# First maxima, V rows, and Q and K stacks with one load a tile, in a four-layer conditioned transformer

## The chip, the cores and the metric
The kernel runs on one core of a Trainium2 chip. The metric is the device time of one execution in microseconds (us). It was run three times before the change: 1475.84, 1484.27 and 1488.26 us, median 1484.27.

## The reference
An input x of 2 × 1024 × 256 goes through four layers, l0, l1, l2 and l3, in float32; a vector of 256 for each batch conditions the normalisations. The change touches the two layers with 16 heads of 16 channels, l1 and l3. Both have this core:

```
h = norm(x), scaled and shifted by the condition
q, k, v = h @ W + b                      # 2 x 16 heads x 1024 x 16
q, k = rotary(q), rotary(k)              # l3 only
out = softmax(q @ k.T * scale) @ v       # 1024 x 1024 for each head; l3 adds a mask
x = x + out @ Wo + bo
```

l1 divides the softmax by 16 in the end, l3 scales the scores by 1/4 ahead of it. l0 is a linear attention, l2 an attention of one head of 256 channels with an MLP, and l3 ends with an MLP.

## The kernel before, in words
Each engine has its own list of instructions, written out by hand, and semaphores order them. GpSimd (POOL) and SyncE (SP) issue the DMAs that matter here.

**Q, K and V (`pe_qkv`, `act_qkv`, `dve_qkv`, `pool_qkv`).** The 2048 tokens go through in four chunks of 512. A chunk's normalised tile is transposed on TensorE, modulated by ScalarE (line 407) and split by GpSimd into a high and a low part (line 415), so that float32 products are three products of rounded parts (lines 436 to 438). A chunk gives four pieces (Q and K, two halves of the channels each, 128 × 512). A piece too is split into high and low (`act_high`, then `dve_low` in l1 or `pool_low` in l3). It lies in one of four buffers in SBUF and is stored by SyncE to DRAM in one DMA of both parts (`sp_parts`, line 1106). The next piece may write the buffer once that store has landed (`piece_free`). V is computed in rows, four tiles of 128 tokens a chunk with six products each, into PSUM banks 2 and 3; VectorE adds the bias row and writes `Vh` (line 1084).

**Stacks (`stack`).** For each head e, GpSimd loads a stack of Q and one of K from DRAM into slot e % 4, twice: partitions 0 to 47 for the maxima and 64 to 111 for the scores. A stack has three parts, so that one product of 48 rows and some constant rows is the product high × low + low × high + high × high. Each of the four is two loads, the two stored parts (line 1024) and the repeated high part (line 1026): eight DMAs a head, and in l3 a ninth for the mask row (line 1029). One semaphore a slot counts them all. GpSimd waits ahead of them for the last score of the head that had the slot.

**Maxima (`pe_max`, `dve_max`).** For each tile g of 128 queries TensorE computes the scores against all 1024 keys (line 931), and VectorE takes their negative maximum (line 1094). The maxima run LEAD = 14 tiles ahead of the scores. The first EARLY = 6 stand between the last pieces and V rows of the last chunk and share one pair of banks; the others alternate between two pairs.

**Turn.** When a head's eight maxima are there, GpSimd splits them into high and low (`split_max`, lines 1227 and 1230), TensorE transposes them (`turn`, line 1137), ScalarE copies the row out of PSUM (line 1186), and GpSimd writes it by a DMA into two rows of the Q stack (`max_row`, line 1236), where the score product subtracts it. For head e + 1 the turn stands in TensorE's list after the fourth tile of head e.

**Scores and values (`pe_heads`, `act_heads`).** For each of the 256 tiles u of keys: the scores, transposed, in two halves (line 1130), the exponential on ScalarE (line 1206), and the weighted sum with V (line 1147), two tiles later. The maximum of tile u + 14 stands beside the score of tile u.

**GpSimd's order in the heads (`pool_heads`).** For each e: the stack of head e + 3, the split and the row of head e + 1, then in e = 1 to 4 an addition to X (line 463), and in the last heads of the layer the splitting of later weights. The last heads of a layer have no stack left to load.

**The first layer.** `dve_cond2` builds the modulations and four rows for l1 on VectorE (lines 599 to 628) and the gated weights; its copies of transposed exponentials (line 808) come after it.

## Time and profile before

| | |
|---|---|
| median of three runs | 1484.27 us |
| profiled execution | 1478.42 us |
| its span | 1476.6 us |
| mean granted clock of TensorE | 0.931 |
| TensorE, VectorE, ScalarE, GpSimd busy | 91%, 70%, 58%, 42% |
| moved by DMA | 111.11 MB |

The profiled execution's time has 1.8 us outside the span. In rows of the timeline, the name of the engine stands first: PE is TensorE, PEld its weight load, DVE VectorE, ACT ScalarE, POOL GpSimd, SPq SyncE's queue. L1137 is line 1137 of the kernel before. What stands in square brackets is the idle time of the engine before the row and what ended it. A granted clock of 1.00 is 2.4 GHz and of 0.50 1.2 GHz. A row of the table by windows has the window in us, its length, the busy us and (x) instructions of PE, PEld, DVE, ACT and POOL, then the granted clock, the DMA share and the GB/s moved. A row of the DMA issues has what was issued and how often, KB each, and the median us from issue to landing. A group of instructions has busy us in total and ns of one, then the idle time before the group.

### The profile page before, as it was taken

To read this page: it belongs to the slowest core of one execution; us is meant where nothing else is said; L and a number is where in the kernel's file an instruction comes from. 1 tells how busy PE (TensorE), PEld (TensorE's weight loads), DVE (VectorE), ACT (ScalarE), POOL (GpSimd) and SP (SyncE) were. 2 spreads that over 40 slices of the span, in tenths; PEclk is the share of its full clock that TensorE was granted. 3 is DMA by queue.
4 is the path that set the end of the run, shared out by engine and by line. 5 is a ranking of instruction groups with operands and counts; after the bars stand their busy time and mean duration, and the time that the engine had idled before them with its cause. 6 is when DMAs were issued, how large, how long until landed. Compare 5 with 4: busy or idle time off the path is not lost.

```text
span 1476.6 us, 24634 instructions
## 1 busy us (share of the span) xinstructions
PE 1347.6 (91%) x9496; PEld 801.1 (54%) x9496; DVE 1040.7 (70%) x1333; ACT 849.1 (58%) x1585; POOL 622.4 (42%) x967
## 2 busy tenths in 40 slices
PE   6977899999999998698996999989999999999898
PEld 5876733443443345565654898743434333335698
DVE  6656577997997977736553565889989989963532
ACT  3425437887886884232332662338878878856442
POOL 3544615543443534521225343837545445434120
PEclk9889967998997998899998999979999999969999
DMA  7010723543443421100000002534334434311101
GB/s 265 1 4 14 237 93 78 145 121 80 111 113 90 111 52 50 62 0 1 1 1 29 1 1 94 184 101 104 88 83 100 102 104 122 101 34 31 44 15 44
DMA packets 76279, 111.11 MB, mean 75 GB/s; under 512 B 20500, under 2 KB 49942, under 8 KB 75766
## 3 DMA queue, kind: packets, MB, share of 16 engines
q0 software_dynamic: 30944, 51.42, 14.7%
q1 hardware_dynamic: 44500, 57.29, 12.2%
q8 instruction: 77, 1.26, 0.4%
q10 hardware_dynamic: 720, 0.83, 0.2%
q14 instruction: 38, 0.31, 0.1%
HBM read 77.09 MB, written 27.66 MB: 71 GB/s over the span
## 4 chain that ended last, share of the span: by engine, by line
PE 67%; POOL 10%; DVE 9%; issue 3%; DMA 2%; ACT 2%; SPq 0%; POOLq 0%
PE PS L931 19%; PE PS L1147 17%; PE PS L436 7%; PE PS L438 7%; PE PS L437 7%; POOL arena_r L1026 4%; POOL arena_r L1024 3%; PE PS L435 3%; PE PS L1437 2%; DVE nmx L1094 1%; PE PS L1130 1%; PE PS L1137 1%; PE PS L1479 1%; POOL arena_r L1029 1%; DVE stats L310 1%
## 5 line engine op out<-in xcount | busy, mean ns | idle before, releaser
L1094 DVE TENSOR_REDUCE nmx<-PS 128x1 f32<-128x1024 f32 x512 | 624.4, 1224 | 96.5 <-PE PS L931 80.7
L1206 ACT ACTIVATE arena<-PS 128x512 f32<-128x512 f32 x1024 | 555.9, 595 | 165.2 <-PE PS L1130 165.2
L931 PE MATMUL PS<-arena_r 49*128 49x512 f32 x1024 | 401.9, 476 | 9.3 <-DVE nmx L1094 7.0
L1130 PE MATMUL PS<-arena_r 51*128 51x512 f32 x1024 | 397.8, 470 | 0.0
L1147 PE MATMUL PS<-arena,Vc 128*32 128x256 f32 x4096 | 363.2, 429 | 2.4
L931 PEld LDWEIGHTS PS<-arena_r 49*128 49x128 f32 x1024 | 165.0, 199 | 227.1 <-issue 201.5
L1024 POOL DMA_DIRECT2D arena_r<-pqk x256 | 128.8, 503 | 222.9 <-PE PS L1130 218.7
L1147 PEld LDWEIGHTS PS<-arena,Vc 128*32 128x32 f32 x4096 | 114.6, 149 | 186.7 <-ACT arena L1206 131.5
L1130 PEld LDWEIGHTS PS<-arena_r 51*128 51x128 f32 x1024 | 162.6, 196 | 10.6 <-ACT arena L1206 9.1
L1026 POOL DMA_DIRECT2D arena_r<-pqk x256 | 125.7, 491 | 1.6 <-issue 1.6
L415 POOL TENSOR_TENSOR hT_r<-hT,hT_r 128x512 fp32r<-128x512 f32 x48 | 63.2, 1322 | 140.1 <-ACT hT_r L407 139.2
L407 ACT ACTIVATE hT<-PS,ab 128x512 f32<-128x512 f32 x56 | 43.1, 777 | 91.2 <-PE PS L390 91.1
L493 DVE TENSOR_TENSOR X<-PS,X 128x512 f32<-128x512 f32 x40 | 27.3, 688 | 88.2 <-PE PS L438 67.0
L438 PE MATMUL PS<-split_r,arena_r 128*128 128x256 f32 (+1 forms) x288 | 84.9, 295 | 0.0
L1236 POOL DMA_DIRECT2D arena_r<-mrow x64 | 39.0, 610 | 102.9 <-ACT mrow L1186 102.9
L1668 DVE TENSOR_TENSOR arena_r<-arena,arena_r 128x512 fp32r<-128x512 f32 x64 | 56.7, 915 | 34.4 <-ACT arena_r L1658 34.4
L1658 ACT ACTIVATE arena<-PS,cols 128x512 f32<-128x512 f32 x64 | 45.1, 705 | 51.9 <-PE PS L438 48.1
L436 PE MATMUL PS<-split_r,arena_r 128*128 128x256 f32 x256 | 72.5, 283 | 0.0
L437 PE MATMUL PS<-wM_r,arena_r 128*128 128x256 f32 x256 | 72.4, 283 | 0.0
L390 PE MATMUL PS<-ident,xh 128*128 128x128 f32 x224 | 34.0, 297 | 40.4 <-DVE xh L354 19.0
L1553 POOL TENSOR_TENSOR arena_r<-arena,split_r 128x512 fp32r<-128x512 f32 x16 | 22.2, 1385 | 103.8 <-ACT split_r L1539 103.8
L336 POOL TENSOR_SCALAR ve<-mv 128x4 f32<-128x4 f32 x32 | 11.5, 360 | 113.4 <-DVE mv L314 75.7
(189 smaller groups left out, 2183.0 us busy)
## 6 DMA issues: line engine op xcount, KB each, us to landing
arena_r<-pqk POOLq DMA_DIRECT2D x256, 128.0 KB, 2.9
pqk<-arena_r SPq DMA_DIRECT2D x32, 512.0 KB, 3.9
arena_r<-pqk POOLq DMA_DIRECT2D x256, 64.0 KB, 2.9
od<-OE SPq DMA_DIRECT2D x64, 128.0 KB
Vc<-arena SPq DMA_DIRECT2D x64, 64.0 KB, 3.3
...
X<-in_x SPq DMA_DIRECT2D x4, 512.0 KB, 6.6
```

What stands on the lines that cost most here:

```text
L415: nc.gpsimd.tensor_tensor(hT_r[:, c % 2, 1, m, :], hT[:, c % 2, 1, m, :], hT_r[:, c % 2, 0, m, :].bitcast(F32), ALU.subtract).then_inc(S[" ...
L436: nc.tensor.matmul(out, lhs[0], rhs[0], start=start, stop=False)
L437: nc.tensor.matmul(out, lhs[0], rhs[1], start=False, stop=False)
L438: return nc.tensor.matmul(out, lhs[1], rhs[0], start=False, stop=stop)
L931: last = nc.tensor.matmul(bank(max_bank(g) + half), QS_r[0:MAX_ROWS, s, t * P:(t + 1) * P], KS_r[0:MAX_ROWS, s, half * CW:(half + 1) * CW] ...
L1024: pool.dma_start(dst[g:g + PARTS * HD, s, :], PQK[qk, e].rearrange("d s t -> (d s) t")).then_inc(S[f"stack_{s}"], 16)
L1026: pool.dma_start(dst[g + PARTS * HD:g + STACK * HD, s, :], PQK[qk, e, :, qk, :]).then_inc(S[f"stack_{s}"], 16)
L1094: nc.vector.tensor_reduce(nmx[:, g // TT % 4, g % TT:g % TT + 1], bank2(max_bank(g)), AX.X, ALU.max, negate=True).then_inc(S["max_used"], 1)
L1130: nc.tensor.matmul(bank(b), KS_r[rows_, s, t * P:(t + 1) * P], QS_r[rows_, s, half * CW:(half + 1) * CW], start=True, stop=True).then_inc( ...
L1147: last = nc.tensor.matmul(PS[32 * j:32 * j + 32, 3, 0:256], Vc[:, e % 2, :, t], PT[:, u % 4, 256 * j:256 * j + 256], start=(t == 0), stop= ...
L1206: nc.scalar.activation(PT[:, u % 4, half * CW:(half + 1) * CW], bank(item % RING), ACT.Exp, scale=HEADS[L]["scale"]).then_inc(S["ring_used ...
L1668: nc.vector.tensor_tensor(G_r[:, c % 2, 1, f, :], G[:, c % 2, 1, f, :], G_r[:, c % 2, 0, f, :].bitcast(F32), ALU.subtract).then_inc(S["gel ...
```

## The change
1. **Stacks in three parts.** The scratch in DRAM has three parts a channel instead of two. SyncE stores a piece in two DMAs, the high part as soon as ScalarE has made it, both parts when the low one is there. A stack is then one load of 48 rows: four a head instead of eight, and two mask rows in l3.
2. **Two kinds of stack.** The loads for the maxima (`max_stack`) and those for the scores (`exp_stack`) have semaphores and places of their own. The former wait for the maxima of the head that had the slot, the latter for its scores. TensorE waits for the latter at the first tile of a head.
3. **Order on GpSimd.** In `pool_heads` the split and the row of head e + 1 stand ahead of the loads, which are `exp_stack(e + 3)` and `max_stack(e + 4)`. In `pool_qkv` the first two stacks of maxima stand ahead of those of scores.
4. **V rows.** Those of chunks 0 and 1 stay where they were. Those of chunks 2 and 3, eight tiles, stand one by one ahead of the maxima 4 to 11; EARLY is 4. The bias is a seventh product of each tile, with 33 rows, of which two are not zero: the high and the low part of the bias. ScalarE copies V to `Vh` (`act_values`): chunks 0 and 1 behind the last pieces of the chunk, chunks 2 and 3 at the end of `act_qkv`. VectorE has no part in V.
5. **Constants.** VectorE makes the selector `sel` at the start (three fills and a copy) and splits the two bias rows in `dve_cond2` (four operations on 33 partitions or one).

The diff, without its unchanged lines:

```diff
@@ -60,7 +60,7 @@
 TURN = 3
-EARLY = 6
+EARLY = 4
@@ -136,10 +136,11 @@
         for i in range(LDS):
-            COUNTS[f"pqk_{i}"] = (HEADED, 16 * (NQK // 4))
+            COUNTS[f"pqk_{i}"] = (HEADED, 32 * (NQK // 4))
             COUNTS[f"max_row_{i}"] = (HEADED, 16 * (NH // LDS))
-            COUNTS[f"stack_{i}"] = (HEADED, 16 * 8 * (NH // LDS))
+            COUNTS[f"max_stack_{i}"] = COUNTS[f"exp_stack_{i}"] = (HEADED, 16 * 2 * (NH // LDS))
@@ -161,8 +162,9 @@
         wM, wM_r = sb_r("wM", [P, 8, CC * D])
+        rows, rows_r = sb_r("rows", [P, len(ROWS), D])
+        sel, sel_r = sb_r("sel", [33, P])
         cols = sb("cols", [P, NCOL])
-        rows = sb("rows", [P, len(ROWS), D])
@@ -192,6 +194,9 @@
         Q4 = NT * D
+        vbias_r = rows_r[0:33, ROW["bq0"]:ROW["bv0"] + 1, :]
@@ -252,7 +257,7 @@
         wM2 = wM[:, 4:8, :].rearrange("p a b -> p (a b)").rearrange("p (f d) -> p f d", f=FC)
-        PQK = nc.dram_tensor("pqk", (2, NH, HD, PARTS, T), F32, kind="Internal").ap()
+        PQK = nc.dram_tensor("pqk", (2, NH, HD, STACK, T), F32, kind="Internal").ap()
@@ -573,6 +578,12 @@
         def dve_cond(dve):
             nc.vector.memset(zeros8[:, :], 0.0)
+            nc.vector.memset(sel[:, :], 0.0).then_inc(S["sel"], 1)
+            dve.wait_ge(S["sel"], 1)
+            for q in (0, 32):
+                nc.vector.memset(sel[q:q + 1, :], 1.0).then_inc(S["sel"], 1)
+            dve.wait_ge(S["sel"], 3)
+            nc.vector.tensor_copy(sel_r[:, :], sel[:, :]).then_inc(S["sel"], 1)
         def dve_small(dve):
@@ -618,6 +629,12 @@
             dve.wait_ge(S["more_rows"], 16)
+            for i, L in enumerate(HEADED):
+                bias = rows[:, ROW[HEADS[L]["bv"]], :]
+                nc.vector.tensor_copy(vbias_r[:, i], bias[0:33]).then_inc(S["v_bias"], 1)
+                dve.wait_ge(S["v_bias"], 2 * i + 1)
+                nc.vector.tensor_tensor(vbias_r[32:33, i], bias[32:33], vbias_r[32:33, i].bitcast(F32), ALU.subtract
+                                        ).then_inc(S["v_bias"], 1)
@@ -851,8 +868,8 @@
         HEADS = {
-            "l1": dict(w=wB, col=COL_L1, bv="bv1", scale=1.0, rope=False, loads=8, rsum=1.0 / 16.0),
-            "l3": dict(w=wB, col=COL_L3, bv="bv3", scale=HD ** -0.5, rope=True, loads=9, rsum=1.0),
+            "l1": dict(w=wB, col=COL_L1, bv="bv1", scale=1.0, rope=False, loads=2, rsum=1.0 / 16.0),
+            "l3": dict(w=wB, col=COL_L3, bv="bv3", scale=HD ** -0.5, rope=True, loads=3, rsum=1.0),
@@ -890,17 +907,24 @@
                         pe_max(pe, L, j)
-                for p in range(2):
-                    if d:
-                        pe.wait_ge(*at("v", L, 2 * (d - 1) + p + 1))
-                    for q in range(2):
-                        for k in range(CC):
-                            last = product(PS[:, 2 + p, q * D:(q + 1) * D],
-                                           h_tile(SITE[L], k, CT * d + 2 * p + q), qkv_w(L, 2, k),
-                                           k == 0, k == CC - 1)
-                    last.then_inc(S["vp"], 1)
-                    if d == NC - 1:
-                        pe_max(pe, L, 2 * CC + p)
+                if d < NC - 2:
+                    for n in range(CT * d, CT * d + CT):
+                        pe_value_rows(pe, L, n)
+        def pe_value_rows(pe, L, n):
+            d, p, q = n // CT, n % CT // 2, n % 2
+            if d and q == 0:
+                pe.wait_ge(*at("v", L, 2 * (d - 1) + p + 1))
+            if n == 0:
+                pe.wait_ge(S["sel"], 4)
+                pe.wait_ge(S["v_bias"], 2 * len(HEADED))
+            dst = PS[:, 2 + p, q * D:(q + 1) * D]
+            for k in range(CC):
+                product(dst, h_tile(SITE[L], k, n), qkv_w(L, 2, k), k == 0, False)
+            last = nc.tensor.matmul(dst, sel_r[:, :], vbias_r[:, HEADED.index(L)], start=False, stop=True)
+            if q:
+                last.then_inc(S["vp"], 1)
@@ -917,7 +941,7 @@
         def pe_max_ready(pe, L, g):
             if t == 0:
-                pe.wait_ge(*at(f"stack_{e % LDS}", L, 16 * HEADS[L]["loads"] * (e // LDS + 1)))
+                pe.wait_ge(*at(f"max_stack_{e % LDS}", L, 16 * HEADS[L]["loads"] * (e // LDS + 1)))
@@ -946,7 +970,7 @@
         def piece_free(eng, L, i):
             if i >= 4:
-                eng.wait_ge(*at(f"pqk_{i % 4}", L, 16 * (i // 4)))
+                eng.wait_ge(*at(f"pqk_{i % 4}", L, 32 * (i // 4)))
         def act_high(act, L, i):
@@ -1004,7 +1028,8 @@
                                ).then_inc(S["ones"], 16)
-        def stack(pool, L, e):
+        def max_stack(pool, L, e):
@@ -1015,19 +1040,24 @@
                 for i in range(4):
-                    pool.wait_ge(*at(f"pqk_{i}", L, 16 * (NQK // B // 4) * (e // H + 1)))
+                    pool.wait_ge(*at(f"pqk_{i}", L, 32 * (NQK // B // 4) * (e // H + 1)))
+            if e >= LDS:
+                pool.wait_ge(*at("max_scores", L, TT * (e - LDS + 1)))
+            stack_rows(pool, L, e, 0, S[f"max_stack_{s}"])
+        def exp_stack(pool, L, e):
                 pool.wait_ge(*at("ring_full", L, RING_AT[TT * (e - LDS) + TT - 1, 1] + 1))
+            stack_rows(pool, L, e, GROUP, S[f"exp_stack_{e % LDS}"])
+        def stack_rows(pool, L, e, g, done):
             for qk, dst in ((0, QS_r), (1, KS_r)):
-                for g in (0, GROUP):
-                    pool.dma_start(dst[g:g + PARTS * HD, s, :], PQK[qk, e].rearrange("d s t -> (d s) t")
-                                   ).then_inc(S[f"stack_{s}"], 16)
-                    pool.dma_start(dst[g + PARTS * HD:g + STACK * HD, s, :], PQK[qk, e, :, qk, :]
-                                   ).then_inc(S[f"stack_{s}"], 16)
+                pool.dma_start(dst[g:g + STACK * HD, e % LDS, :], PQK[qk, e].rearrange("d s t -> (d s) t")
+                               ).then_inc(done, 16)
             if L == "l3":
-                pool.dma_start(KS_r[ROW_MASK::GROUP, s, :], MD[e:e + 1, :].to_broadcast([2, T])
-                               ).then_inc(S[f"stack_{s}"], 16)
+                pool.dma_start(KS_r[g + ROW_MASK:g + MAX_ROWS, e % LDS, :], MD[e:e + 1, :]).then_inc(done, 16)
         def pool_qkv(pool, L, prepare=None):
@@ -1043,17 +1073,22 @@
                         if c == NC - 1 and i % 2 == 0:
-                            stack(pool, L, i // 2 % 2)
+                            max_stack(pool, L, i // 2 % 2)
                     if i % 2 == 0:
-                        stack(pool, L, 2 + i // 2 % 2)
+                        exp_stack(pool, L, i // 2 % 2)
             else:
-                for e in range(LDS):
-                    stack(pool, L, e)
+                for e in range(2):
+                    max_stack(pool, L, e)
+                for e in range(2):
+                    exp_stack(pool, L, e)
+            for e in range(2, LDS):
+                max_stack(pool, L, e)
+                exp_stack(pool, L, e)
         def act_qkv(act, L):
@@ -1064,8 +1099,20 @@
                         act_high(act, L, 2 * CC * (c - 1) + j)
+                if 0 < c < NC - 1:
+                    act_values(act, L, c - 1)
                     act_apply(act, SITE[L], X, c + 2)
+            for d in range(NC - 2, NC):
+                act_values(act, L, d)
+        def act_values(act, L, d):
+            b = d // CPB
+            for p in range(2):
+                k = (CT * d + 2 * p) % TT
+                act.wait_ge(*at("vp", L, 2 * d + p + 1))
+                nc.scalar.copy(Vh[:, b * H:(b + 1) * H, :, k:k + 2].rearrange("p h d k -> p k (h d)"),
+                               bank(2 + p).rearrange("p (k n) -> p k n", k=2)).then_inc(S["v"], 1)
         def dve_qkv(dve, L):
@@ -1076,18 +1123,6 @@
                         dve_max(dve, L, j)
-                b = d // CPB
-                for p in range(2):
-                    dve.wait_ge(*at("vp", L, 2 * d + p + 1))
-                    for q in range(2):
-                        k = (CT * d + 2 * p + q) % TT
-                        last = nc.vector.tensor_tensor(
-                            Vh[:, b * H:(b + 1) * H, :, k],
-                            PS[:, 2 + p, q * D:(q + 1) * D].rearrange("p (h d) -> p h d", h=H),
-                            rows[:, ROW[HEADS[L]["bv"]], :].rearrange("p (h d) -> p h d", h=H), ALU.add)
-                    last.then_inc(S["v"], 1)
-                    if d == NC - 1:
-                        dve_max(dve, L, 2 * CC + p)
         def dve_max(dve, L, g):
@@ -1101,9 +1136,11 @@
                 t0 = (c % CPB) * CW
+                dst = PQK[qk, h0:h0 + H // 2, :, :, t0:t0 + CW].rearrange("h d s t -> (h d) s t")
+                sp.wait_ge(*at("qk_high", L, i + 1))
+                sp.dma_start(dst[:, PARTS, :], pieces_r[:, i % 4, qk, :].bitcast(F32)).then_inc(S[f"pqk_{i % 4}"], 16)
                 sp.wait_ge(*at("qk_low", L, i + 1))
-                dst = PQK[qk, h0:h0 + H // 2, :, :, t0:t0 + CW]
-                sp.dma_start(dst.rearrange("h d s t -> (h d) s t"), pieces_r[:, i % 4, :, :].bitcast(F32)
+                sp.dma_start(dst[:, 0:PARTS, :], pieces_r[:, i % 4, :, :].bitcast(F32)
@@ -1152,6 +1189,9 @@
             for g in range(EARLY, LEAD):
+                n = CT * (NC - 2) + g - EARLY
+                if n < NT:
+                    pe_value_rows(pe, L, n)
@@ -1164,6 +1204,7 @@
                 if t == 0:
+                    pe.wait_ge(*at(f"exp_stack_{e % LDS}", L, 16 * HEADS[L]["loads"] * (e // LDS + 1)))
@@ -1200,7 +1241,7 @@
                         if u < 4:
-                            act.wait_ge(*at(f"pqk_{u}", L, 16 * (NQK // 4)))
+                            act.wait_ge(*at(f"pqk_{u}", L, 32 * (NQK // 4)))
@@ -1239,11 +1280,14 @@
             for e in range(NH):
-                if LDS <= e + 3 < NH:
-                    stack(pool, L, e + 3)
                     max_row(e + 1)
+                if LDS <= e + 3 < NH:
+                    exp_stack(pool, L, e + 3)
+                if LDS <= e + 4 < NH:
+                    max_stack(pool, L, e + 4)
```

## Rows read from the trace of the kernel before

**Rows 1.** The page, parts 1 and 5: busy us and share; costliest group.
```profile
PE 1347.6 (91%) x9496; PEld 801.1 (54%) x9496; DVE 1040.7 (70%) x1333; ACT 849.1 (58%) x1585; POOL 622.4 (42%) x967
...
L1094 DVE TENSOR_REDUCE nmx<-PS 128x1 f32<-128x1024 f32 x512 | 624.4, 1224 | 96.5 <-PE PS L931 80.7
```

**Rows 2.** Timeline, l1 at the low clock: start, us, engine, line, names, count.
```profile
212.38 0.79 PE L1130 MATMUL PS<-arena_r 51*128 51x512 f32 x1
...
214.54 0.79 PE L1130 MATMUL PS<-arena_r 51*128 51x512 f32 x1
```

**Rows 3.** Windows of the head stages; last line: sum of five inner lows.
```profile
193.10:237.50 44.40, 43.19 (x207) 15.48 (x207) 28.85 (x24) 20.69 (x40) 13.07 (x26) 0.51 0.14 36
975.00:992.00 17.00, 15.77 (x56) 6.39 (x58) 13.73 (x13) 6.42 (x12) 2.03 (x6) 0.52 0.02 2
245.00:335.00 90.00, 89.16 (x835) 37.07 (x828) 84.60 (x70) 77.61 (x157) 47.14 (x97) 1.00 0.51 127
...
1299.00:1326.40 27.40, 26.47 (x146) 8.80 (x146) 13.99 (x12) 13.05 (x27) 9.21 (x11) 0.52 0.05 13
...
sum 65.00, PE 60.33 PEld 20.17 DVE 30.62 ACT 29.54 POOL 21.13; mean PE 12.07 PEld 4.03 DVE 6.12 ACT 5.91 POOL 4.23
```

**Rows 4.** Waits of TensorE: us in total, times, longest us.
```profile
PE PS L1137 <- POOL msplit L1230: 15.4, 28, 2.5
```

**Rows 5.** Timeline around turns of both layers.
```profile
333.88 0.49 POOL L1024 DMA_DIRECT2D arena_r<-pqk  x1 [2.03 <-issue]
...
336.37 0.28 PE L1137 MATMUL PS<-ident,msplit 128*16 128x128 f32 x1 [1.83 <-POOL msplit L1230]
...
1001.48 0.28 PE L1137 MATMUL PS<-ident,msplit 128*16 128x128 f32 x1 [0.18 <-POOL msplit L1230]
...
1299.93 0.32 PE L1137 MATMUL PS<-ident,msplit 128*16 128x128 f32 x1 [1.67 <-POOL msplit L1230]
```

**Rows 6.** Timeline of a turn in l1 without loads.
```profile
537.69 0.20 POOL L1230 TENSOR_TENSOR msplit<-nmx,msplit 128x8 fp32r<-128x8 f32 x1
...
538.65 0.28 PE L1137 MATMUL PS<-ident,msplit 128*16 128x128 f32 x1
```

**Rows 7.** Groups of GpSimd from 984 to 1290 us.
```profile
L463 POOL TENSOR_TENSOR X<-X,rows 128x1024 f32<-128x1024 f32 x4 | 9.6, 2393 | 0.1
```

**Rows 8.** Timeline of the first layer, VectorE and TensorE.
```profile
84.92 0.43 DVE L627 TENSOR_TENSOR abrow<-abrow,rows 128x256 f32<-128x256 f32 x1
...
90.16 5.49 PE L685 MATMUL PS<-ident,arena 128*128 128x128 f32 x24 [4.96 <-DVE arena L808]
```

**Rows 9.** Timeline of l1, up to its first score.
```profile
150.92 2.07 ACT L367 ACTIVATE xh<-X,shift,rstd 128x256 f32<-128x256 f32 x4
153.63 0.78 ACT L407 ACTIVATE hT<-PS,ab 128x512 f32<-128x512 f32 x1 [0.65 <-PE PS L390]
...
171.28 0.28 PE L436 MATMUL PS<-wM_r,hT_r 128*128 128x256 f32 x1
171.39 0.28 PE L437 MATMUL PS<-wB_r,hT_r 128*128 128x256 f32 x1
...
177.28 0.73 PE L931 MATMUL PS<-arena_r 49*128 49x512 f32 x2 [1.58 <-DMA arena_r<-pqk]
...
200.83 0.79 PE L1130 MATMUL PS<-arena_r 51*128 51x512 f32 x1
```

**Rows 10.** Window of l1; DMA issues of 171 to 174 us.
```profile
172.00:192.00 20.00, 16.36 (x83) 11.41 (x81) 15.04 (x20) 2.91 (x5) 11.80 (x25) 1.00 1.07 333
...
pqk<-arena_r SPq DMA_DIRECT2D x2, 512.0 KB, 10.0
```

**Rows 11.** Window and timeline of l3, up to its first score.
```profile
908.00:952.00 44.00, 44.00 (x238) 38.08 (x237) 36.62 (x47) 19.54 (x32) 32.54 (x38) 1.00 0.46 158
...
967.29 0.74 DVE L982 SCALAR_TENSOR_TENSOR split<-PS,cols,wA 128x512 f32<-128x512 f32 x1
...
983.49 0.79 PE L1130 MATMUL PS<-arena_r 51*128 51x512 f32 x1
```

## The prediction
> **What bounds the kernel now.** I read the page first: TensorE is busy 91% of the span, and the costliest group is VectorE's maxima, 512 of 1.22 us [rows 1], so the two head stages decide, 201 to 560 us and 983 to 1340 us. There a stretch at the full clock (2.4 GHz) does 70 tiles in 90 us, 1.29 us each with the turns, and TensorE is busy 89.2 us of it [rows 3]; at the half clock (1.2 GHz) the timeline shows one tile each 2.17 us [rows 2]. TensorE bounds the steady part, so two things can shorten it: its idle time, and its time at the low clock.
>
> The table by windows has seven low stretches in the head stages: one at each entrance (44.4 and 17 us) and five inside, 65 us together, the last and longest 27.4 us [rows 3]. The waits of TensorE name the idle time: 15.4 us in 28 waits before the turn of a head's maxima (line 1137), released by GpSimd's split (line 1230) [rows 4]. Five of them last 1.67 to 2.5 us (the first 1.83 us before 336.37, the last 1.67 us before 1299.93 [rows 4, 5]), and each stands at the start of one of the five inner low stretches; between them the clock was 1.00. I take the stalls as the cause of the falls. The Trainium skill (TensorE: Matmul & The Clock Gate, Why this matters for your kernels) warns of pauses between bursts of matmuls that are longer than any of these five; by that rule alone they would not have cost the clock, and the trace disagrees in five places of five.
>
> Why is the split late? GpSimd issues a head's eight loads (0.5 us each, nine in l3) between the release by line 1130 and the split. Before 336.37 the fifth issue came 2.03 us late, and TensorE had run dry by the time the split was made [rows 5]. In l3 the ninth issue makes a stall of some 0.18 us a head even without such a delay [rows 5].
>
> **The change, part by part.** The sum is made against the profiled execution, 1478.4 us (span 1476.6); the median of the runs, 1484.3, is 5.9 above it.
>
> *Turn stalls.* The split now stands ahead of the loads and waits for VectorE alone. The last heads of l1, which load nothing, show that order: split over at 537.89, turn at 538.65 without a wait, 0.76 us to spare [rows 6]. So the loads and their delays leave the path: −15.4, of which I keep 1 for splits that are late by themselves: **−14**. What is late next on GpSimd is the first load; it has more than two heads (20 us) to land. Behind the turn stand one row load, four loads (2 us; in l3 six, 3 us) and in four heads an addition of 2.39 us [rows 7], 6 us at most in a head of 8 × 1.29 = 10.3 us. A 2 us delay fits.
>
> *Clock after the turns.* TensorE was busy 60.3 of the 65 us [rows 3] (the rest is stall, counted above). Each gives back 1 − 1.29/2.17 = 0.41: **−25**. Bounds 0 (if the falls have another cause) and −25.
>
> *First layers.* Four operations on VectorE for the two bias rows stand between line 616 and the additions of 0.43 us that they resemble, and TensorE waits 4.96 us for VectorE's copies (line 808) behind them [rows 8]: 4 × 0.43 = **+1.7**. The selector's small fills run at the start, while VectorE awaits X; without that cover they'd cost as much again, so the bounds are 0 and +3.
>
> *Entrance of l1.* The V rows go to ScalarE. Its copies of chunk 0 (priced at 0.7 us by the 0.78 us of line 407) now stand ahead of the four xh tiles (2.07 us), which ran beside TensorE's V products and now follow them, so chunk 2 is modulated 0.7 + 2.0 us later than 153.63 [rows 9], +2.7. Bias products: 16 a layer of 0.12 us, eight of them ahead of the maxima, +1. The V rows of chunk 2 (24 products of 0.12 us) leave the way to the last Q and K pieces [rows 9], −2.9. The first maximum waited 1.58 us for its loads [rows 9]; two loads issued instead of eight come sooner, −1.5. Against that the stores: each piece sends 768 KB instead of 512. From 172 to 192 us the DMA engines were full at 333 GB/s, and the two stores issued from 171 to 174 took 10.0 us [rows 10]. ScalarE's last pieces write into the buffers that these stores read, so they wait for them. Eight pieces add 2.1 MB, 6.3 us at 333 GB/s; some 5 of it ends up in that wait. Then come eight groups of seven products and a maximum, 7 × 0.12 + 2 × 0.23 = 1.3 us each (the maximum's two products have 512 columns where the 0.12 us are for 256). So 2.7 + 1 − 2.9 − 1.5 + 5 is +4, less 1 for the 16 V additions that VectorE loses: the first score at 204 us, where it was 200.83 [rows 9], **+3**. Bounds: −3 with the stores hidden, and +12 if the groups run at the half clock, 2.35 us each.
>
> *Entrance of l3.* From 908 to 952 us TensorE is busy without a break [rows 11], so what it loses counts: V of chunk 2 leaves (−2.9), bias products of two chunks come (+1). From the end of the last piece's line 982, 968.03, to the first score at 983.49 it took 15.5 us [rows 11]; now it is eight groups of 1.3 us, a copy of V, the row's turn and its load, 13.2. Together −4.2: **−4**. No trace of this layout exists; bounds 0 and −6.
>
> *Clock at the entrances.* After the V rows there are still four tiles at VectorE's pace, TensorE under half busy, as where it fell at 975 and at 193 us [rows 3]. So it falls again, I think. How long it stays low is not set by anything I see; the seven lows last 18 us on average. Before, 37 and 8.5 us of it lay behind the first score: 45 × 0.41 = 19. Now 36 × 0.41 = 15: **−4**, bounds −19 and +18 (twice 44 us).
>
> *Free edits.* The V copies (0.7 us each) lie on ScalarE beside VectorE-bound maxima; half as many load issues on GpSimd (0.5 us each) save nothing once the split is ahead of them. The bytes loaded stay the same; without that cover the 2 to 3 us of issues would be back in the turn.
>
> Sum: 1478.4 − 14 − 25 + 1.7 + 3 − 4 − 4 = 1436. Other executions run longer than the profiled one, partly by low stretches at entrances, which stay, so I add 2: **1438 us**.
>
> **Rivals.**
> 1. *Both entrances keep the full clock*, since V rows fill TensorE during the maxima. For: the fall came in maxima without V. Against: the four tiles that remain. 15 us less: 1423.
> 2. *The l1 entrance is bound by transfers.* Stores crowd the last pieces, TensorE idles between them, the clock falls before the V rows, and eight groups of 2.35 us replace 1.3: +8.4, which makes the entrance's upper bound, +12, 9 more than forecast; a low that begins a head earlier adds some 5. For: DMA share 1.07 over 20 us [rows 10]. Against: TensorE waited 1.58 us there already [rows 9] and kept its clock. 1452.
> 3. *The lows inside the heads are not the turns' doing*, or other pauses bring them: the direct 14 us come, the 25 don't: 1463. This is also what the rule of the Trainium skill named above would give. Against it stand five coincidences of five.
> 4. *Slower: the turn waits for VectorE, not for the loads.* GpSimd's split follows the maximum of g = 8e + 15 by 0.5 us, and the spare is 0.76 us, less than one maximum. If VectorE falls one tile behind, each turn stalls 1.29 − 0.76 = 0.5 us: 62 × 0.5 = 31 us instead of 15.4. If that takes the clock as often as the five long stalls did, the entrances' terms are all that is left beside it: 1478.4 + 16 + 1.7 + 3 − 4 = 1495. It decides from a lag of 0.76 us on. Against it: at VectorE's usual pace the split came in time in the heads without loads [rows 6].
> 5. *The change removes no stall*, another late step taking each place: 1484, as the runs now.
>
> **How the numbers follow.** Forecast 0.52, rival 1 0.12, rival 2 0.18, rival 3 0.09, rival 4 0.05, rival 5 0.04. The forecast's own range is 1427 to 1449. The range for 8 in 10 takes in rivals 1 and 2 and reaches to rival 3: 1421 to 1464. Less than 1% either way (14.8 us) can't be told from no change, as the three runs spread over 12 us. Faster than 1469.4: forecast, rivals 1 and 2 and nearly all of rival 3, less what is unforeseen, 0.87; within 1% 0.07; slower 0.06.
>
> **What would show it.** Right: TensorE's waits at the turn for the split sum to 1 or 2 us and not 15.4; the granted clock inside the heads is 1.00 outside the entrances; the tile stays at 1.29 us; the first score comes near 204 us in l1 (after 1.7 us of shift, 206) and near 981 in l3, and the low stretch behind each is about 18 us. Stores issued late in l1's Q, K, V part take over 10 us, and ScalarE waits for a store before one of the last four pieces. Wrong: turns that wait for VectorE's maximum; inner low stretches without a turn stall; a tile over 1.31 us at the full clock, which would mean that more than waits had changed.

## The result, and the profile after

The changed kernel takes 1465.03 us (median of 20 runs, 1457.54 to 1476.89); the kernel before, measured again in 20 runs, 1487.4 us. The ratio is 0.9884, with a 95% interval of 0.9856 to 0.9911: 1.2% faster, where 3.1% was forecast, and the median lies 1 us above the range. Ratios here and below leave out the runs of either kernel that a longer time at the low clock put more than 1.5% above its fastest run; medians and all other columns keep them. The profiled execution took 1462.92 us (span 1460.9, mean granted clock 0.944), 15.5 us less than the one before.

The page, parts 1 and 5, answers to [rows 1]; the tile of maxima is unchanged:

```profile
PE 1336.2 (91%) x9528; PEld 814.8 (56%) x9528; DVE 1025.3 (70%) x1309; ACT 864.6 (59%) x1601; POOL 516.5 (35%) x743
...
L1129 DVE TENSOR_REDUCE nmx<-PS 128x1 f32<-128x1024 f32 x512 | 625.2, 1224 | 61.7 <-PE PS L955 44.7
```

Line numbers have moved: 1167 is the score, 955 the maximum's product, 1174 the turn, 984 ScalarE's piece, 925 the bias product. In the waits of TensorE (total us, times, longest) the turn has gone from 15.4 us [rows 4] to:

```profile
PE PS L1174 <- POOL msplit L1271: 2.0, 2, 1.0
```

These two, of 1.00 us, stand late in each head stage (509.69 and 1275.45 us). The kernel before had them too (507.06 and 1276.80 us), and no load stands ahead of them now: GpSimd's two operations of the split, 0.20 us each elsewhere, take 1.10 and 1.06 us there. Why is open.

```profile
507.39 1.10 POOL L1268 TENSOR_TENSOR msplit<-nmx,zeros 128x8 fp32r<-128x8 f32 x1 [5.19 <-DVE nmx L1129]
508.57 1.06 POOL L1271 TENSOR_TENSOR msplit<-nmx,msplit 128x8 fp32r<-128x8 f32 x1
```

The table by windows, which answers to [rows 3], shows the head stages behind their entrances at the full clock throughout:

```profile
191.50:239.00 47.50, 40.88 (x136) 24.35 (x136) 22.68 (x20) 12.64 (x20) 3.08 (x8) 0.51 0.39 129
239.00:574.00 335.00, 332.44 (x3036) 140.92 (x3034) 308.07 (x282) 280.84 (x561) 108.93 (x215) 1.00 0.53 101
992.50:1004.00 11.50, 9.09 (x44) 3.75 (x47) 8.04 (x8) 6.65 (x14) 2.54 (x6) 0.59 0.04 7
1004.00:1340.00 336.00, 333.44 (x3046) 141.28 (x3039) 302.75 (x270) 281.52 (x564) 141.38 (x273) 1.00 0.51 93
```

So the five inner low stretches are gone with their stalls, in this execution. The scores of l1 take 345 us where they took 370 (228.74 to 573.94, before 200.83 to 571.30), those of l3 344 where they took 371 (995.41 to 1339.68, before 983.49 to 1354.26): 52 us gained, of which 36 are lost again outside the scores: 28 ahead of those of l1, and 9 between those of l1 and l3 (1 comes back behind them). Most of the 9 us are the clock's: between the two head stages the stretches at the half clock sum to 58 us where they summed to 37, and at 0.41 the 21 us more make 8. Of the 21, 14 lie ahead of 900 us, in parts that the change doesn't touch. From the timeline of TensorE, the first scores of l1 and l3, which answer to the last rows of [rows 9] and [rows 11]:

```profile
228.74 0.79 PE L1167 MATMUL PS<-arena_r 51*128 51x512 f32 x1
...
995.41 0.79 PE L1167 MATMUL PS<-arena_r 51*128 51x512 f32 x1
```

They come 27.9 and 11.9 us later; 4.7 us later and 2.5 us earlier were forecast.

**What the entrance of l1 looks like.** The timeline of ScalarE has the last pieces:

```profile
183.77 0.69 ACT L984 ACTIVATE arena_r<-PS,cols 128x512 fp32r<-128x512 f32 x1 [1.24 <-PE PS L443]
189.63 0.69 ACT L984 ACTIVATE arena_r<-PS,cols 128x512 fp32r<-128x512 f32 x1 [5.17 <-DMA pqk<-arena_r]
195.59 0.69 ACT L984 ACTIVATE arena_r<-PS,cols 128x512 fp32r<-128x512 f32 x1 [5.28 <-DMA pqk<-arena_r]
200.69 0.69 ACT L984 ACTIVATE arena_r<-PS,cols 128x512 fp32r<-128x512 f32 x1 [4.41 <-DMA pqk<-arena_r]
```

ScalarE waits 14.9 us for earlier stores. The DMA issues of 180 to 186 us say why: thirteen loads of 192 KB were issued in the same 6 us, and stores that took 10.0 us in the crowd before [rows 10] now take 15.

```profile
arena_r<-pqk POOLq DMA_DIRECT2D x13, 192.0 KB, 10.6
pqk<-arena_r SPq DMA_DIRECT2D x4, 512.0 KB, 14.9
pqk<-arena_r SPq DMA_DIRECT2D x3, 256.0 KB, 14.7
```

TensorE idles meanwhile, the clock falls at 191 us, and the eight groups of V rows come behind the fall. In the timeline of TensorE, first a V tile of chunk 0 at the full clock, then one of the groups:

```profile
153.28 0.38 PE L925 MATMUL PS<-rows_r,sel_r 33*128 33x256 f32 x1
153.59 0.38 PE L441 MATMUL PS<-wM_r,hT_r 128*128 128x256 f32 x1
...
154.81 0.38 PE L441 MATMUL PS<-wM_r,hT_r 128*128 128x256 f32 x1
...
208.12 0.58 PE L441 MATMUL PS<-wM_r,hT_r 128*128 128x256 f32 x1
...
209.70 0.58 PE L925 MATMUL PS<-rows_r,sel_r 33*128 33x256 f32 x1
210.08 1.05 PE L955 MATMUL PS<-arena_r 49*128 49x512 f32 x2
211.06 0.58 PE L441 MATMUL PS<-wM_r,hT_r 128*128 128x256 f32 x1
```

A V tile goes from 153.59 to 154.81, 1.22 us, against 0.72 for its six products: the bias product costs 0.50 us. A group goes from 208.12 to 211.06, 2.94 us. In l3 the groups run at the full clock and take 1.69 us (from one maximum to the next, 979.63 to 981.32):

```profile
979.63 0.63 PE L955 MATMUL PS<-arena_r 49*128 49x512 f32 x2
...
981.10 0.38 PE L925 MATMUL PS<-rows_r,sel_r 33*128 33x256 f32 x1
981.32 0.63 PE L955 MATMUL PS<-arena_r 49*128 49x512 f32 x2
```

**Two parts of a time.** Every run lists its mean granted clock c and its span s, and so its time at the half clock, 2(1 − c)s. Over the 20 runs of the changed kernel a straight line of the time against it has a slope of 0.43; over 24 runs of the kernel before also 0.43, close to the 0.41 that the prediction worked out from two tile times. Over the runs of the other kernels, 6 or 12 each, and the other sets of the kernel before it is 0.33 to 0.43. Below, a run's *direct part* is its time less 0.41 of its low time. Within a kernel its standard deviation is 1 to 2 us, where the times spread over 11 to 59. Where TensorE isn't the bound at the low clock, 0.41 takes off too much, so a few us between kernels mean little.

The clocks of the 20 runs of the kernel before are not on record. In four other sets of its runs the direct part was 1394 us (1393.8 to 1395.3), which makes 228 us of low time out of 1487.4 us. After, it is 1398.1, and the low time 164 us. **The clock gave 26 us, and the direct part lost 4.** Forecast were 29 from the clock and 13 from the direct part.

### The profile page after: what moved, and what is told of

Its sections match the earlier page's. It is cut to its first block, busy times and chain, and to the rows that moved or that the text cites. A ratio compares the mean times of both kernels' runs of the same rounds, so it can differ in the third digit from the quotient of the medians.

```text
span 1460.9 us, 24563 instructions
## 1 busy us (share of the span) xinstructions
PE 1336.2 (91%) x9528; PEld 814.8 (56%) x9528; DVE 1025.3 (70%) x1309; ACT 864.6 (59%) x1601; POOL 516.5 (35%) x743
## 4 chain that ended last, share of the span: by engine, by line
PE 77%; DVE 7%; DMA 2%; ACT 2%; issue 2%; POOL 1%; SPq 0%; ACTq 0%; POOLq 0%
PE PS L955 23%; PE PS L1184 21%; PE PS L441 8%; PE PS L442 7%; PE PS L443 7%; PE PS L440 3%; PE PS L1481 2%; PE PS L1167 1%; PE PS L395 1%; PE PS L1523 1%; DMA pqk<-arena_r 1%; PE PS L1174 1%; DVE stats L315 1%; DVE xh L362 1%; PE PS L925 1%
## 5 line engine op out<-in xcount | busy, mean ns | idle before, releaser
L955 PE MATMUL PS<-arena_r 49*128 49x512 f32 x1024 | 381.7, 454 | 10.1 <-DVE nmx L1129 6.8
L1167 PE MATMUL PS<-arena_r 51*128 51x512 f32 x1024 | 379.5, 451 | 0.0
L1184 PE MATMUL PS<-arena,Vc 128*32 128x256 f32 x4096 | 345.4, 409 | 2.5
L955 PEld LDWEIGHTS PS<-arena_r 49*128 49x128 f32 x1024 | 160.1, 190 | 204.7 <-issue 184.0
L1167 PEld LDWEIGHTS PS<-arena_r 51*128 51x128 f32 x1024 | 157.1, 187 | 10.6 <-ACT arena L1247 9.1
L1057 POOL DMA_DIRECT2D arena_r<-pqk x256 | 130.2, 515 | 5.8 <-PE PS L1167 2.3
L1268 POOL TENSOR_TENSOR msplit<-nmx,zeros 128x8 fp32r<-128x8 f32 x64 | 14.4, 225 | 300.8 <-DVE nmx L1129 300.8
L498 DVE TENSOR_TENSOR X<-PS,X 128x512 f32<-128x512 f32 x40 | 27.3, 687 | 88.1 <-PE PS L443 67.0
L395 PE MATMUL PS<-ident,xh 128*128 128x128 f32 x224 | 36.1, 309 | 40.2 <-DVE xh L359 18.9
L441 PE MATMUL PS<-hT_r,work_r 128*128 128x512 f32 x128 | 52.4, 409 | 7.6 <-POOL hT_r L420 6.8
```

What stands on the lines that cost most here:

```text
L395: last = nc.tensor.transpose(PS[:, m, k * P:(k + 1) * P], xh[:, c % 2, k, m * P:(m + 1) * P], ident[:, :])
L441: nc.tensor.matmul(out, lhs[0], rhs[0], start=start, stop=False)
L955: last = nc.tensor.matmul(bank(max_bank(g) + half), QS_r[0:MAX_ROWS, s, t * P:(t + 1) * P], KS_r[0:MAX_ROWS, s, half * CW:(half + 1) * CW] ...
L1057: pool.dma_start(dst[g:g + STACK * HD, e % LDS, :], PQK[qk, e].rearrange("d s t -> (d s) t")).then_inc(done, 16)
L1167: nc.tensor.matmul(bank(b), KS_r[rows_, s, t * P:(t + 1) * P], QS_r[rows_, s, half * CW:(half + 1) * CW], start=True, stop=True).then_inc( ...
L1184: last = nc.tensor.matmul(PS[32 * j:32 * j + 32, 3, 0:256], Vc[:, e % 2, :, t], PT[:, u % 4, 256 * j:256 * j + 256], start=(t == 0), stop= ...
```

## The experiments

Each ran in 6 or 12 executions beside the kernel before, on the chip of its set. The columns are the median, that of the kernel before beside it, the ratio with its interval, and the medians of direct part and low time. The low time of the kernel before is itself 210, 235, 243 and 258 us in the four sets, so low times and medians of different sets can differ by some tens of us without any edit; the direct parts don't.

| kernel | us | before | ratio (95%) | direct | low |
|---|---|---|---|---|---|
| the change | 1465.0 | 1487.4 | 0.988 (0.986–0.991) | 1398.1 | 164 |
| order_only | 1476.3 | 1494.8 | 0.998 (0.992–1.003) | 1393.4 | 201 |
| kinds_order | 1452.6 | 1494.8 | 0.986 (0.978–0.993) | 1383.4 | 168 |
| after_oldv | 1450.9 | 1494.8 | 0.984 (0.977–0.991) | 1382.0 | 168 |
| after_oldd | 1469.8 | 1494.8 | 0.992 (0.986–0.999) | 1396.5 | 179 |
| no_bias | 1465.7 | 1490.2 | 0.989 (0.982–0.996) | 1388.6 | 186 |
| bias_128 | 1473.7 | 1490.2 | 0.995 (0.991–0.999) | 1392.8 | 197 |
| loads_first | 1468.0 | 1490.2 | 0.989 (0.982–0.996) | 1400.9 | 167 |
| late_loads | 1452.9 | 1490.2 | 0.981 (0.976–0.987) | 1379.6 | 178 |
| add_late | 1483.9 | 1501.4 | 0.995 (0.991–1.000) | 1390.2 | 227 |
| copies_only | 1462.2 | 1501.4 | 0.980 (0.973–0.986) | 1384.1 | 190 |
| after_late | 1456.4 | 1501.4 | 0.978 (0.972–0.984) | 1393.9 | 151 |
| kinds_first | 1533.5 | 1501.4 | 1.015 (1.004–1.027) | 1400.7 | 325 |
| groups_two | 1450.6 | 1479.9 | 0.978 (0.969–0.986) | 1379.9 | 171 |
| groups_one | 1442.2 | 1479.9 | 0.978 (0.972–0.983) | 1379.8 | 154 |

### What took the stalls away

**order_only**: the kernel before, with this edit in `pool_heads`:

```
-                if LDS <= e + 3 < NH:
-                    stack(pool, L, e + 3)
                 if e + 1 < NH:
                     split_max(e + 1)
                     max_row(e + 1)
+                if LDS <= e + 3 < NH:
+                    stack(pool, L, e + 3)
```

> The kernel before with one edit: in the heads GpSimd makes the split and the row of head e + 1 ahead of the eight loads of head e + 3. Theory 1 (the order alone removes the stalls of the turn and with them the inner low stretches): turn waits of 15.4 us fall to about 2, the five inner lows (65 us) go, and the kernel is 13 + 25 = 38 us faster than before. One thing could take back up to 10 us: the eight loads (0.5 us each, then some 3 us to land) now start after the row of head e + 1, and its one semaphore must be complete 5.5 tiles (7.1 us) later, when the maxima of head e + 3 begin; a wait of TensorE for a load would show it. Theory 2 (the stalls go because the change halves the load issues, or because a load of maxima no longer waits for scores): this kernel gains nothing, 0 us.

The turns are free, but the waits of TensorE name a new releaser, and the timeline has one of its 24 waits; the window behind it is a new low stretch:

```profile
PE PS L931 <- DMA arena_r<-md: 9.8, 14, 2.3
PE PS L931 <- DMA arena_r<-pqk: 9.1, 10, 1.8
...
PE PS L1137 <- POOL msplit L1230: 1.5, 2, 0.8
```

```profile
342.54 0.65 PE L931 MATMUL PS<-arena_r 49*128 49x512 f32 x1 [1.73 <-DMA arena_r<-pqk]
...
342.70:373.50 30.80, 30.80 (x172) 10.05 (x172) 16.91 (x14) 15.81 (x31) 9.43 (x20) 0.50 0.24 63
```

18.9 us of load waits for 15.4 of turn waits: the direct part is where it was. Theory 1 missed: its "one thing" took back all of the direct gain and not up to 10 us. Theory 2 (only fewer issues help) isn't shown by this kernel alone.

**kinds_order**: the same and the two kinds of stack, each with its semaphore (two loads a kind and tile); the loads for the maxima are issued one head earlier, as in the change.

> The kernel before with the new order on GpSimd and the two kinds of stack (own semaphores and places), but two parts in DRAM, one store a piece and two loads a kind and tile, and V as before. Theory 1: 38 us faster than before, no wait of TensorE for a load; the first scores stay near 201 and 983 us. Rival (the entrance is paid through the order of the first loads, maxima of two heads first, not through stores or V rows): the first score of l1 comes 10 us or more later, and the gain is under 30 us.

Direct part 1383.4, 11 us under the kernel before. The median is 42 us lower, but the ratio gives 1.4%, 21 us. Turn waits are down to

```profile
PE PS L1153 <- POOL msplit L1247: 4.9, 3, 2.9
```

and no wait for a load is left in the heads. The clock did fall twice inside them, though, once behind a pause of 2.0 us for which the profile names no releaser, once behind one of the turn waits, of 1.00 us:

```profile
331.99 0.46 PE L936 MATMUL PS<-arena_r 49*128 49x512 f32 x1 [2.02 <-issue]
...
1267.35 0.28 PE L1153 MATMUL PS<-ident,msplit 128*16 128x128 f32 x1 [1.00 <-POOL msplit L1247]
```

The low stretches behind them took 34 and 14 us. Its first scores came at 201.86 and 982.99 us, so the order of the first loads costs 1 us at most, and the rival falls.

**loads_first**: the changed kernel, with the old order.

```
+                if LDS <= e + 3 < NH:
+                    exp_stack(pool, L, e + 3)
+                if LDS <= e + 4 < NH:
+                    max_stack(pool, L, e + 4)
                 if e + 1 < NH:
                     split_max(e + 1)
                     max_row(e + 1)
-                if LDS <= e + 3 < NH:
-                    exp_stack(pool, L, e + 3)
-                if LDS <= e + 4 < NH:
-                    max_stack(pool, L, e + 4)
```

> The changed kernel with the old order in the heads: the loads of head e + 3 (scores) and e + 4 (maxima), four issues in l1 and six in l3, stand ahead of the split and the row of head e + 1. Theory 1 (the place of the loads made the stalls): the late issues of 2 us come back ahead of the split; turn waits of 6 to 12 us and one to four inner low stretches: 15 to 30 us slower than the change. Theory 2 (the halved number of issues took the stalls away): turn waits stay under 3 us, 0 us.

```profile
PE PS L1174 <- POOL msplit L1271: 3.2, 3, 1.2
```

**kinds_first**: kinds_order with the loads ahead of the split, as in the last edit; eight issues a head, ten in l3.

> The kernel before with the two kinds of stack alone: two parts in DRAM, eight load issues a head (nine or ten in l3), which stand ahead of the split and the row as before; V as before. With the order changed as well the turn waits were 4.9 us and the kernel 42 us faster; with half the issues ahead of the split they were 3.2 us. Theory (it takes either half the issues or the new order): turn waits of 10 to 20 us, several inner low stretches, 0 to 10 us faster than before. Rival (two kinds of stack are what helps, since the loads for the maxima no longer wait for a score): turn waits under 5 us, 30 us faster or more.

```profile
PE PS L1153 <- POOL msplit L1247: 27.0, 29, 2.9
```

Together: with eight issues the order matters (27.0 against 4.9 us of turn waits, 325 against 168 us of low time); with four it hardly does (3.2 against 2.0, direct 2.8 us apart, and 17 us of low time in two stretches inside l3's heads in the one profile). My theory for loads_first was wrong: half the issues would have done without the order. That kinds_first is worse than the kernel before fits its tenth issue in l3 (0.5 us more in each head, where the ninth already ended 0.18 us late [rows 5]), but this wasn't tried by itself.

### Whether a stall takes the clock

**add_late**: after_oldv (below), with GpSimd's addition to X moved between a wait and the split it releases, in four heads of each layer.

```
             def split_max(e):
                 pool.wait_ge(*at("max_used", L, TT * (e + 1)))
+                if 2 <= e <= NC + 1:
+                    add_row(pool, SITE[L], e - 2, row)
...
-                if 1 <= e <= NC:
-                    add_row(pool, SITE[L], e - 1, row)
```

> The changed kernel with V as before, and in heads 1 to 4 of both layers GpSimd's addition to X (2.39 us) stands between the arrival of the maxima and their split, instead of behind the loads: eight turns come 2.39 - 0.76 = 1.6 us late, nothing else changes. The direct part of a time is here the time less 0.41 of what the run spent at the half clock (from its mean granted clock). Theory (a stall of this kind takes the clock): direct part +13 (1382 to 1395), and up to eight inner low stretches of 3.4 to 30 us, 60 to 140 us more at the low clock, in all 37 to 70 us slower than with V as before (1451). Rival (the inner low stretches came from something else): +13 us and no more low time, 1464.

Waits of TensorE; then one of the stalls in the timeline, and the window behind it:

```profile
PE PS L1154 <- POOL msplit L1250: 11.4, 8, 1.6
```

```profile
273.53 0.28 PE L1154 MATMUL PS<-ident,msplit 128*16 128x128 f32 x1 [1.56 <-POOL msplit L1250]
...
274.50:299.00 24.50, 24.50 (x137) 8.14 (x137) 13.47 (x11) 12.48 (x25) 5.60 (x12) 0.52 0.48 85
```

The stalls are as long as worked out, 1.56 us, but there are six of them: two of the eight moved additions fall into stretches at the half clock, where TensorE doesn't wait, and the other two waits in the row are the 1.01 us that were there before. Four of the six had a low stretch behind them, of 6.8, 23.9, 27.3 and 6.8 us; the other two had none. Against after_oldv the direct part rose by 8 and the low time by 59 us, or by 44 if each is taken against the kernel before in its own set (258 and 243 us). So the clock (18 to 24 us) costs two to three times what the stalls do. The rival falls, and so does, once more, the rule of the Trainium skill that the prediction weighed (TensorE: Matmul & The Clock Gate, Why this matters for your kernels): pauses shorter than those it warns of take the clock, though not each time.

The other traces bear this out. In all 16 there are 30 low stretches inside the heads, behind the entrances, and each of them begins at a pause of TensorE of 1.00 us or more. Of the 29 pauses of 1.00 to 1.03 us at the full clock 10 had a low stretch behind them, of the 13 of 1.67 to 2.5 us 12. The changed kernel keeps its two pauses of 1.00 us; that neither took the clock in its profiled execution is in part luck (in bias_128 both did).

### Where the direct gain went: stores or V

**after_oldv**: the changed kernel with V as before (rows behind their pieces, bias on VectorE, EARLY 6, no `sel`). **after_oldd**: the changed kernel with two parts in DRAM, one store a piece, two loads a kind and tile:

```
-                pool.dma_start(dst[g:g + STACK * HD, e % LDS, :], PQK[qk, e].rearrange("d s t -> (d s) t")
+                pool.dma_start(dst[g:g + PARTS * HD, e % LDS, :], PQK[qk, e].rearrange("d s t -> (d s) t")
+                               ).then_inc(done, 16)
+                pool.dma_start(dst[g + PARTS * HD:g + STACK * HD, e % LDS, :], PQK[qk, e, :, qk, :]
                                ).then_inc(done, 16)
```

> The changed kernel with V as it was before (rows of all chunks behind their pieces, bias added by VectorE, EARLY 6); three parts in DRAM and the order stay. Theory 1 (of the 27.9 us by which the first score of l1 comes later, about half is the stores: the high parts stored a second time crowd the loads, ScalarE waits for stores ahead of its last three pieces; the other half is V: bias products of 0.5 us, copies ahead of the next chunk, and eight V rows that run at the half clock): ScalarE still waits for stores, 8 to 15 us, first score near 212, 28 us faster than before. Rival A (the V rows alone made it late): first score near 203, 38 us faster. Rival B (the stores alone): first score near 220 or later, 22 us faster or less.

> The changed kernel with two parts in DRAM, one store a piece and two loads a kind and tile; V as in the change. Theory 1: ScalarE no longer waits for stores (under 2 us), the first score of l1 comes near 214 (2.9 from the first layer and the stages ahead, 5 from bias products and copies, the rest from V rows at the half clock), and the kernel is 25 us faster than before. Rival A (V alone made it late): first score near 225, no better than the change, 18 us faster. Rival B (the stores alone): first score near 205, 35 us faster.

Together with kinds_order (both as before) these are a square of two edits at the new order:

| direct part; first maximum to first score of l1 | V as before | V as changed |
|---|---|---|
| two parts | 1383.4; 25.2 us | 1396.5; 38.6 us |
| three parts | 1382.0; 30.8 us | 1398.1; 43.6 us |

Three parts cost 5 us at the entrance of l1, where ScalarE waits for stores (11.8 us in after_oldv against 5.3 in kinds_order, 14.9 in the change against none in after_oldd). The direct part doesn't show it: −1.4 and +1.6. One saving elsewhere is a wait of 2.8 us at l3's first turns, which both kernels with two parts have. V costs 13 at the entrance, which counts the half clock and four V tiles that stood ahead of the first maximum before, and **13 to 16 in the direct part**. In the ratios that can't be seen: 0.984 for after_oldv and 0.988 for the change, with intervals that overlap. Rival A of after_oldv was right about the price of V and wrong about the first score (207.63, not 203). In after_oldd the first score came at 222.24 and not at 214. No store is waited for, but the clock fell at 185.7 us all the same, behind a wait of 2.61 us for the first load, and the groups ran at the half clock.

**no_bias**: the seventh product left out, and V's bias with it.

```
-                product(dst, h_tile(SITE[L], k, n), qkv_w(L, 2, k), k == 0, False)
-            last = nc.tensor.matmul(dst, sel_r[:, :], vbias_r[:, HEADED.index(L)], start=False, stop=True)
+                last = product(dst, h_tile(SITE[L], k, n), qkv_w(L, 2, k), k == 0, k == CC - 1)
```

> The changed kernel without the bias product (the seventh of each V tile); the bias of V is left out. In the changed kernel a V tile is 1.22 us against 0.72 before, so a bias product costs 0.50 us and not 0.12. Theory: all 32 are in TensorE's way in their stages (16 x 0.5 ahead of the maxima, 16 in the groups, these at the half clock in l1): 4 us earlier at the first maximum of l1 and of l3, a group of l1 2.4 instead of 2.94 us, in all 15 to 20 us faster than the change, 1445 to 1450. Rival (the waits for stores and for VectorE behind them fill up what the bias products leave): under 6 us faster than the change.

Direct part 9.5 us under the change, the first score of l1 6.9 us earlier in the profile. Its low time was 186 us, so the median didn't move: the theory's 1445 to 1450 missed by 16 us.

**bias_128**: selector and bias with 128 rows.

```
-        sel, sel_r = sb_r("sel", [33, P])
+        sel, sel_r = sb_r("sel", [P, P])
...
-        vbias_r = rows_r[0:33, ROW["bq0"]:ROW["bv0"] + 1, :]
+        vbias_r = rows_r[:, ROW["bq0"]:ROW["bv0"] + 1, :]
...
-                nc.vector.tensor_copy(vbias_r[:, i], bias[0:33]).then_inc(S["v_bias"], 1)
+                nc.vector.tensor_copy(vbias_r[:, i], bias).then_inc(S["v_bias"], 1)
```

> The changed kernel with selector and bias of 128 rows instead of 33 (the added rows of the selector are zero). Theory (the 0.50 us of a bias product come from the change of the number of rows between products, 128 to 33 and back, which keeps a weight load from running beside the product ahead of it): a V tile goes back to about 0.84 us, seven products at 0.12, and the kernel is 8 to 12 us faster than the change. Rival (the 0.50 us come from something else of the product, its weights or where it writes): 1.22 us a tile as before, 0 us.

The timeline of TensorE, a V tile from its bias product to the next:

```profile
169.41 0.28 PE L925 MATMUL PS<-rows_r,sel_r 128*128 128x256 f32 x1
...
170.24 0.28 PE L925 MATMUL PS<-rows_r,sel_r 128*128 128x256 f32 x1
```

0.83 us: the 0.38 us beyond 0.12 came from the number of rows. The direct part fell by 5.3, less than the 8 to 12 us of the theory; the median rose by more, with 197 us of low time. Why this kernel was low longer I can't say; its profiled execution has 68 us in one stretch at the entrance of l1, and 10 us behind its two pauses of 1.00 us at the turn.

**copies_only**: after_oldv with ScalarE's copies in place of VectorE's additions; the bias of V is left out.

```
                     for j in range(2 * CC):
                         act_high(act, L, 2 * CC * (c - 1) + j)
+                    act_values(act, L, c - 1)
```

> The changed kernel with V rows where they were before (behind the pieces of each chunk, EARLY 6), copied by ScalarE as in the change, without the bias product: the bias of V is left out. The direct part (time less 0.41 of the time at the low clock) was 1382 with V as before, 1398 in the change, 1389 in the change without bias products. Theory: of the 7 us between 1382 and 1389 the copies ahead of the normalised tiles on ScalarE are 2 to 4 (chunk 2 later) and the place of the V rows among the maxima the rest: 1384 to 1386. Rival A (the copies are all of it): 1389. Rival B (the place is all of it): 1380 to 1382.

Direct part 1384.1, as the theory had it: the copies cost 2.1 us. So of V's 16.1, 9.5 are bias products, 2.1 copies, and 4.5 were left for the place of the rows. With 1 to 2 us of spread in each kernel these are good to 1 or 2 us.

### The crowd of loads

**late_loads** is after_oldv, **after_late** the change itself, each with one more wait in `pool_qkv`, in l1:

```
                 for e in range(2):
                     max_stack(pool, L, e)
+                pool.wait_ge(*at("qk_low", L, NQK - 1))
                 for e in range(2):
                     exp_stack(pool, L, e)
```

> The changed kernel with V as it was before, and in l1 GpSimd waits, after the loads for the maxima of heads 0 and 1, until the last piece but one is made, and only then loads the rest. Theory (twelve loads of 192 KB issued in the same 8 us as the last stores make these take 10 to 16 us, and ScalarE waits 11.8 us for them): stores take 3 to 5 us, ScalarE waits under 2 us, the first score of l1 comes near 202 instead of 207.6, 4 to 6 us faster than the changed kernel with V as before (1451), and 42 to 50 faster than before. Rival (the stores are slow by themselves, from their short rows and the two stores a piece): first score stays at 207 or comes later.

> The changed kernel as it is, with one wait: in l1 GpSimd loads the scores' stacks and those of heads 2 and 3 only when the last piece but one is made. Theory (twelve loads beside the stores cost the changed kernel 14.9 us of waits of ScalarE, but half of that is given back since the groups of V rows behind them are not late by themselves): ScalarE's waits for stores under 2 us, the first score of l1 near 214 to 218 instead of 228.7, direct part 1398 less 5 to 9. Rival (the stores are slow by themselves, since each piece sends 768 KB): first score over 224, under 3 us gained.

DMA issues of 176 to 190 us in late_loads, and its first score:

```profile
pqk<-arena_r SPq DMA_DIRECT2D x4, 512.0 KB, 7.3
pqk<-arena_r SPq DMA_DIRECT2D x3, 256.0 KB, 5.3
```

```profile
199.90 0.79 PE L1148 MATMUL PS<-arena_r 51*128 51x512 f32 x1
```

Stores take half as long as in the change and ScalarE waits for none. The first score is 7.7 us earlier than in after_oldv, but the direct part falls by only 2.4 us, and the median doesn't fall; 4 to 6 us were expected. In the change the wait is worth more. ScalarE's waits and the first score of after_late:

```profile
ACT arena_r L984 <- DMA pqk<-arena_r: 2.8, 1, 2.8
```

```profile
215.57 0.79 PE L1168 MATMUL PS<-arena_r 51*128 51x512 f32 x1
```

The first score is 13 us earlier, the direct part 4.2 and the median 8.6 us lower. The groups still ran at the half clock.

**groups_two** and **groups_one**: after_late without bias products and copies, VectorE adding the bias as before; the V rows of chunks 2 and 3, or of chunk 3 alone, among the maxima (G is 2 or 1).

```
             for g in range(EARLY, TILES):
+                n = CT * (NC - G) + g - EARLY
+                if n < NT and n % 2:
+                    dve_values(dve, L, n // 2)
                 dve_max(dve, L, g)
```

> The changed kernel with the late loads of the kernel of that name, and V's bias added by VectorE as before: no bias products, no copies on ScalarE; the V rows of chunks 2 and 3 stay among the maxima 4 to 11, each pair's four additions ahead of the maximum behind it. Theory (of the direct 16 us that the V part costs, 9.5 are bias products, 2 the copies, and 4.5 the place of the rows among the maxima, in part VectorE's wait for stores that is gone with the late loads): direct part 1394 - 9.5 - 2 = 1382 or a little more, and the low time stays at the changed kernel's 150 to 165 us, since TensorE has work among the maxima: 1445 to 1450. Rival (without bias products the groups are as thin as the bare maxima, and the low time goes to 175 to 190): 1455 to 1460.

> The same, but only the V rows of chunk 3 stand among the maxima 4 to 7; those of chunk 2 are behind its pieces, as before, so that TensorE has 2.9 us of work more between the pieces of l1 that wait for ScalarE. Theory: direct part 1380 to 1382, the clock falls later in the entrance of l1 (behind the pieces), low time 160 to 180: 1447 to 1455. Rival (the fall is set by the maxima alone, wherever the V rows stand): low time as with V as before, 178, and 1453.

Both direct parts (1379.9, 1379.8) are that of late_loads (1379.6). So with late loads the place of the rows costs nothing. How the 4.5 us go away is shown in part: late loads take 4.2 us off the change and 2.4 off after_oldv, so 1.8 were the place meeting the stores. The other 2.7 aren't accounted for: beside late loads the bias products and copies together come to 14.0 us (1393.9 − 1379.9), where the kernels above gave 11.6. Whether it pays through the clock stays open. groups_two had from 123 to 186 us of low time in six runs, groups_one 138 to 171, late_loads 168 to 192. groups_one has the lowest median of all, 1442.2, under its theory's 1447 to 1455, but by the ratios it, groups_two and after_late can't be told apart; all three beat the kernel before, and groups_one and after_late the change (groups_two's interval touches that of the change).

## Why the prediction was wrong, step by step

- **Turn stalls, −14**: right, 15.4 to 2.0 us. The reason was too narrow. It spoke of the order; half the issues do it as well, and the order alone only exchanges the wait for one on loads, which is gone with the two kinds of stack (kinds_order). Fewer issues and the new order with one kind of stack were not tried. "Half as many load issues save nothing once the split is ahead of them" holds but for one wait of 2.9 us (turn waits of 4.9 us in kinds_order, 2.0 in after_oldv). The 1 us kept for splits that are late by themselves is 2.0, and each of these two pauses can take the clock.
- **Clock after the turns, −25, and at the entrances, −4**: right in sum, 64 us less low time, −26, but partly by luck. All five inner stretches went, and behind the first scores 19 us were left where 36 were forecast. The low of l1 lasted 47.5 us and not 18, but only 10 of them lie behind the first score; ahead of it are 37, where 8 were. In the profiled executions the low time fell from 126 to 58 us in the head stages and rose from 79 to 107 elsewhere, for which the forecast had no term. Rival 3 fell, here and in add_late.
- **First layers, +1.7**: VectorE's four operations take 1.5 us, as said, but l1's first product of Q starts at 140.35 instead of 137.44, 2.9 us later. Part of the rest is the low clock; it wasn't followed up.
- **Entrance of l1, +3**: the step that failed. The tiles behind the copies (2.3 us measured for 2.7), V of chunk 2 (−2.3 for −2.9: 0.3 us more of idle time ahead of each of two pieces) and the stores (5 for 5) were sized well. The first score came 27.9 us later, 25 without the shift of the first layer, where 3 were forecast and 12 was the upper bound. Three terms were not sized well. A bias product costs 0.50 us and not 0.12: 4 us instead of 1 ahead of the first maximum, 4 more in the groups. The first maximum waited 1.40 us for its load, where 1.58 were to shrink by 1.5. And the groups took 2.94 us and not 1.3, 23.5 us instead of 10.4, since the clock fell ahead of them. This is rival 2, for which the text had 0.18; its own price, 2.35 us a group, left out what the changes of rows cost. Of the groups' 13 us too many, 10 are the half clock (8 × (2.94 − 1.69)) and so stand in the 26 us above and not in the direct part; what fails there is the price of V.
- **Entrance of l3, −4**: wrong by its terms for rows. Bias products took 4 us where 1 was counted, and eight groups 8 × 1.69 = 13.5 us where 10.4 were. From the first maximum to the first score it took 32.1 us, 1.5 more than before.
- **The sum.** The whole direct part was forecast at −14 + 1.7 + 3 − 4 = −13 and came out at +4. V accounts for the 17 us between them: its edits stood in the sum with about −3 (+1.7 for the split biases, +0.8 in l1 without the stores and loads, less 1 for the additions, −4.2 in l3), and cost 16: 9.5 for the bias products, 2 for the copies and 4.5 beyond them. Without them the median is 1450.9 (after_oldv, in another set of runs).
- **Rivals 4 and 5**: all waits at the turn sum to 2.0 us; neither came.

The fault behind it: the price of 0.12 us was taken from products between products of the same 128 rows. The trace before had the other case in sight. A maximum's two products of 49 rows, 0.23 us each, stand between pieces of 128 rows, and the next piece began 0.66 us after their start, not 0.46:

```profile
177.28 0.73 PE L931 MATMUL PS<-arena_r 49*128 49x512 f32 x2 [1.58 <-DMA arena_r<-pqk]
177.94 0.50 PE L436 MATMUL PS<-hT_r,wM_r 128*128 128x512 f32 x1
```
